# Moving the second batch's causal output projection, and identity products in the opening

## The diff under test

The second batch's projection no longer runs in its own slots 4 to 7. The four extra slots do its steps 0 to 3 (pairs 0 to 3), and pairs 4 to 7 become eight pieces `causal_out(0..7)` of two products each, three and two in local slot 2 and three in local slot 3. They go into one whole bank of the MLP, and one addition, `causal_add`, takes it to the accumulator in local slot 3. The heads' outputs of pairs 4 to 7 therefore get a place of their own, in buffers of other tensors (`late_heads`). `heads_out` in a slot without a step now waits for the low part of the next queries, for a logit, or for the heads before. In slot 1 of the first batch TensorE makes ten identity products at the end of the slot's work.

```diff
@@ -109,10 +109,10 @@
 def y_step(b, p, par):
 
     if p >= 4:
-        return (b, p - 4, par) if has_scores(b) else None
-    if isinstance(b, int) and b == 0:
+        return (b, p - 4, par) if b < B - 1 else None
+    if b == 0:
         return None
-    return (b - 1, p + 4, 1 - par)
+    return (b - 1, p + 4 if b < B else p, 1 - par)
 
 
 def taken(b, p, i, a):
@@ -168,7 +168,15 @@
         nmax = sb("nmax", [P, RING, 2, TT])
         rsum = sb("rsum", [P, RING, 2, TT])
         rinv = sb("rinv", [P, RING, 2, TT])
-        o = sb("o", [P, 4, T])
+        o = sb("o", [P, RING, T])
+        late_heads = w["late_heads"]
+
+        def heads(b, h):
+
+            if b == B - 1 and h >= RING:
+                return late_heads[h - RING]
+            return o[:, h % RING, :]
+
 
         Lf = L[:].rearrange("p r h k -> p (r h k)")
         raw = Lf[:, 6 * LSZ:6 * LSZ + 2 * HD]
@@ -240,7 +248,8 @@
                 eng.wait_ge(sem, HP * B)
 
         w["done_with"] = {"scores": scores_read, "values": values_weighed}
-        w["causal"].update(logits=s_L, turned=s_T, copied=s_C, added=s_Ya, pairs_k=s_k)
+        w["causal"].update(logits=s_L, turned=s_T, copied=s_C, heads_out=s_O, added=s_Ya, x_plus_bo=s_xbo, pairs_k=s_k)
+        w["heads"], w["wo_pairs"] = [heads(B - 1, h) for h in range(HP)], wo
         block = ctx.enter_context(nc.Block())
         xv = x.rearrange("b (t p) d -> p (b t) d", p=P)
 
...
@@ -534,9 +540,13 @@
                     hb, h, _ = tail
                     for a in range(2):
                         act.wait_ge(s_PV[a], at(hb, HP, h + 1))
-                    act.wait_ge(s_Y, at(b, HP, p - 4))
-
-                    nc.scalar.activation(tiles_of(o[:, h % 4, :]), backwards(ps_o), ACT.Copy).then_inc(s_O, 1)
+                    if hb == B - 1 and h < RING:
+                        act.wait_ge(s_Y, HP * hb - HP + 4 + 2 * (h // 2) + 2)
+                    elif h >= RING and hb < B - 1:
+                        act.wait_ge(s_Y, HP * hb + 2 * (h // 2) - 2)
+                    elif h == RING:
+                        act.wait_ge(w["attn"]["w_lo1"], 2)
+                    nc.scalar.activation(tiles_of(heads(hb, h)), backwards(ps_o), ACT.Copy).then_inc(s_O, 1)
 
                 if (b, p) == (B - 1, 6):
                     act.wait_ge(s_V, HP * B)
@@ -792,10 +802,10 @@
                 elif here == (3, 8):
                     q_T(1)
 
-            def keep_busy(n):
+            def keep_busy(n, ps=bank[2]):
 
                 for _ in range(n):
-                    nc.tensor.matmul(bank[2][:, 0:P], ident[:], ident[:], start=True, stop=True)
+                    nc.tensor.matmul(ps[:, 0:P], ident[:], ident[:], start=True, stop=True)
 
             keep_busy(WARM_UP)
             transpose_x(0)
@@ -865,8 +875,12 @@
                         pe.wait_ge(s_Ve, at(hb, HP, 4 if h == 0 else 8))
                     if step is not None:
                         pe.wait_ge(s_Ya, at(step[0], HP, step[1] + 1))
+                    elif lead is not None:
+                        pe.wait_ge(s_ql, at(b, HP, p + 2))
+                    elif has_scores(b):
+                        pe.wait_ge(s_L, taken(b, p, 1, 0))
                     else:
-                        pe.wait_ge(s_ql, at(b, HP, p + 2))
+                        pe.wait_ge(s_O, at(hb, HP, h))
                     for step_, (j, places) in enumerate(((0, ((0, 0), (1, 0))), (1, ((2, 0), (3, 0))),
                                                          (3, ((2, 384), (3, 384))), (2, ((4, 0), (4, 256))))):
                         for f in {0: (0, 1), 1: (2, 3), 3: (), 2: (4,)}[j]:
@@ -890,15 +904,13 @@
                     pe.wait_ge(s_O, min(at(b, HP, p - 2), HP * B))
                     if lead is not None:
                         pe.wait_ge(s_ql, at(b, HP, p + 2))
-                    elif has_scores(b):
-                        pe.wait_ge(s_L, taken(b, p, 1, 0))
-                    else:
-                        pe.wait_ge(s_Ya, at(b, HP, p - 4))
+                    elif b == B and p > 0:
+                        pe.wait_ge(s_Ya, HP * (B - 1) + p)
                     for u in range(2):
                         t = 2 * (j % 2) + u
                         for w in range(2):
                             pr = 2 * g + w
-                            last = nc.tensor.matmul(ps_o[:, u * D:u * D + D], o[:, pr % 4, t * P:t * P + P], wo[:, pr, :],
+                            last = nc.tensor.matmul(ps_o[:, u * D:u * D + D], heads(yb, pr)[:, t * P:t * P + P], wo[:, pr, :],
                                                     start=(w == 0), stop=(w == 1))
                     last.then_inc(s_Y, 1)
 
@@ -957,6 +969,9 @@
                 if early(b, p):
                     pe.wait_ge(s_Ve, p + 1)
                     values_of(item, ps_v0[p])
+                if (b, p) == (0, 1):
+                    pe.wait_ge(s_Ve, 3)
+                    keep_busy(10, ps_v0[0])
                 local(b, p, 7)
                 heads_out()
                 local(b, p, 8)
@@ -1644,6 +1659,14 @@
         nc.vector.tensor_tensor(a, ps_o[:, 0:D], a, ALU.add).then_inc(att["x_out"], 1)
 
     @steps
+    def causal_add(n):
+
+        dve.wait_ge(w["causal"]["x_plus_bo"], B)
+        dve.wait_ge(mlp["causal_out"], 1)
+        a = w["acc"][:, (B - 1) * TT:B * TT, :]
+        nc.vector.tensor_tensor(a, ps_mlp[:].rearrange("p (t d) -> p t d", t=TT), a, ALU.add).then_inc(mlp["causal_added"], 1)
+
+    @steps
     def statistics(p):
 
         hs, stats, mv, ve = w["hs2"][:, p % 2], w["stats"], w["mv"], w["ve"]
@@ -1730,6 +1753,8 @@
             gated(pair(s - 4), 2)
             statistics(pair(s - 3))
             values_out(tile(s - 1, 0))
+            if s == 3:
+                causal_add(0)
             normalise_k(tile(s - 1, 0))
             mlp_add(pair(s - 4))
             mlp_normalise(pair(s - 3))
@@ -1895,6 +1920,19 @@
         bank_written(7, "OT_out")
 
     @steps
+    def causal_out(n):
+
+        t, some = n // 2, range(RING + 2 * (n % 2), RING + 2 * (n % 2) + 2)
+        if n == 0:
+            pe.wait_ge(w["causal"]["heads_out"], HP * B)
+            pe.wait_ge(w["causal"]["added"], HP * B - 4)
+        for h in some:
+            last = nc.tensor.matmul(ps_mlp[:, t * D:t * D + D], w["heads"][h][:, t * P:(t + 1) * P], w["wo_pairs"][:, h, :],
+                                    start=(h == RING), stop=(h == HP - 1))
+        if n == 2 * TT - 1:
+            last.then_inc(mlp["causal_out"], 1)
+
+    @steps
     def project_out(g):
 
         bank_read(7)
@@ -1907,7 +1945,7 @@
     def mlp_T(p):
 
         if p == 0:
-            pe.wait_ge(w["causal"]["added"], HP * B)
+            pe.wait_ge(mlp["causal_added"], 1)
         pe.wait_ge(mlp["hn"], 2 * (p + 1))
         pe.wait_ge(mlp["x_out"], p)
         for t in range(2):
@@ -1980,7 +2018,15 @@
             shift_last(pair(s - 3))
             project_v(tile(s - 1, 0))
             second(pair(s - 4))
+            if s == 2:
+                causal_out(0)
+                causal_out(1)
+                causal_out(2)
             q_T(tile(s - 1, 0))
+            if s == 3:
+                causal_out(5)
+                causal_out(6)
+                causal_out(7)
             project_k(tile(s - 1, 1))
             k_T(tile(s - 1, 0))
             weigh_values(tile(s - 2, 0))
@@ -1999,6 +2045,9 @@
             weigh_values(tile(s - 2, 1))
             q_T(tile(s - 1, 1))
             hidden(pair(s - 3), 0)
+            if s == 2:
+                causal_out(3)
+                causal_out(4)
             input_T(tile(s, 1))
             project_k(tile(s, 0))
     return run, (input_T, k_T, project_k, project_q, project_v, q_T, scores)
...
@@ -2061,6 +2110,7 @@
     w["written"], w["read_by"] = {}, {}
     w["w_two"] = [((c["wv_hi"][:], c["wv_lo"][:]), (c["wk_hi"][:, 0:FI], c["wk_hi"][:, FI:2 * FI]))]
     w["w_raw"].append(sb("w_raw1", [P, 3 * FI])[:])
+    w["late_heads"] = [w["w_raw"][1][:, n * T:n * T + T] for n in range(HP - RING - 1)] + [w["last_heads"]]
     qk_parts, v_parts = sb("wqk1", [P, 2, 2 * FI], F32R), sb("wv1", [P, 2, FI], F32R)
     w["w_two"].append(tuple((parts[:, 0, :], parts[:, 1, :]) for parts in (qk_parts, v_parts)))
 
@@ -2096,7 +2146,7 @@
     two_uses(nc, ctx, w,
              [("v", [P, TT, HD], F32), ("causal_PT", [P, 5, T], F32)],
              [("w1_hi", [P, DEPTH, 2 * HID], F32R), ("w1_lo", [P, DEPTH, 2 * HID], F32R), ("G", [P, 3, 2 * P], F32),
-              ("Hh", [P, 2, 3, 2 * P], F32)])
+              ("Hh", [P, 2, 3, 2 * P], F32), ("last_heads", [P, T], F32)])
 
 
 def rope_constants():
```

More of the change, by code:

```diff
@@ L301, in turn @@
                         load_shifted(sp, c["hs"], xf, t, w["attn"][f"hs{t}"])
-                if not isinstance(b, int) or b < B - 2:
-                    sp.wait_ge(s_Ya, at(b, HP, 2))
-                    sp.dma_start(xb[:, par], xv[:, bass.ds(b * TT + 2 * TT, TT), :]).then_inc(s_x[par], 16)
             for b in range(B):
@@ L2011 @@
```

(2 more changed lines are left out.)

## What the kernel has to compute

```python
x = L0_attn_x                       # (16, 512, 128) f32
xn = _layernorm(x, axis=-1)
# causal attention: 16 heads of 64, relative position bias
q, k, v = heads(xn @ Wq), heads(xn @ Wk), heads(xn @ Wv)
logits = (q @ k.T + causal_mask + pos_bias) / dh
attn = softmax(logits) @ v          # (B, T, 1024)
attn = attn @ Wo + bo
# a transformer of 2 layers on (B, 512, 128): local attention (window 64, 8 heads), then a gated MLP
for l in range(2):
    h = shift_token(y); q, k, v = split(h @ wqkv[l])
    y = y + local_attention(rotary(l2norm(q)), rotary(l2norm(k)), v) @ wo[l]
    h = layernorm(shift_token(y)) @ w1[l] + b1[l]; a, g = split(h)
    y = y + (a * gelu(g)) @ w2[l] + b2[l]
return x + attn + y                 # both start from xn
```

## The kernel as it stood

| | before |
|---|---|
| median of 3 runs | 369.39 us (369.13 to 369.55) |
| the profiled execution | 369.61 us, span 367.8 us on its slowest core, core 2 |
| TensorE matmul busy | 338.7 us (92%) |
| ScalarE busy | 288.0 us (78%) |
| VectorE busy | 266.8 us (73%) |
| GpSimd busy | 237.7 us (65%) |
| chain that ended last | TensorE 57%, VectorE 9%, DMA 8%, issue 7%, GpSimd 7%, ScalarE 6% |

### One profiled run, no edit

How to read it: one execution, slowest core, us unless ns; L and a number is a source line. 1 busy time by engine, 2 the same in 40 slices (tenths; PEclk the granted TensorE clock), 3 DMA queues, 4 the chain that set the end, 5 groups by cost and what they waited for, 6 DMA issues and landing times.

```text
span 367.8 us, 9572 instructions; the slowest of 8 cores (365.1 to 367.8 us)
## 1 busy us (share of the span) xinstructions
PE 338.7 (92%) x3198; PEld 263.5 (72%) x3198; DVE 266.8 (73%) x700; ACT 288.0 (78%) x812; POOL 237.7 (65%) x311
## 2 busy tenths in 40 slices
PE   7879999999999999988998889999999998998695
PEld 6656677777777777656766667777777886776595
DVE  3665786666666666667898988888988988895342
ACT  2398878888888888775578779898989989897841
POOL 1389765483464544557899888688697768764301
PEclk9998999999999999999999999999999999999999
DMA  3896400000000060010003020030201112030100
GB/s 73 194 208 168 124 1 2 3 0 2 3 0 3 0 202 8 4 57 10 10 14 88 8 52 2 17 73 17 58 18 39 34 24 53 14 74 17 31 16 14
DMA packets 24476, 15.93 MB, mean 43 GB/s; under 512 B 13087, under 2 KB 21611, under 8 KB 24427
## 3 DMA queue, kind: packets, MB, share of 16 engines
q1 hardware_dynamic: 24251, 15.25, 17.7%
q10 hardware_dynamic: 176, 0.07, 0.1%
HBM read 9.13 MB, written 0.55 MB: 26 GB/s over the span
## 4 chain that ended last, share of the span: by engine, by line
PE 57%; DVE 9%; DMA 8%; issue 7%; POOL 7%; ACT 6%; SPq 5%; DVEq 0%; POOLq 0%; ACTq 0%
PE banks L877 9%; PE banks L855 8%; PE banks L833 8%; DMA f_hs<-xf 4%; PE banks L738 3%; PE banks L1891 3%; PE banks L740 3%; PE banks L739 3%; PE banks L901 2%; DMA f_causal_L<-in_L_attn_Wv 2%; PE banks L1850 2%; PE banks L1960 2%; PE banks L1857 2%; POOL f_causal_L L1253 2%; POOL f_rn L1273 2%
## 5 line engine op out<-in xcount | busy, mean ns | idle before, releaser
L388 POOL TENSOR_SCALAR f_causal_L<-f_causal_L,rinv 128x128 f32<-128x128 f32 (+3 forms) x128 | 65.3, 533 | 56.0 <-DVE rinv L684 56.0
L494 ACT ACTIVATE f_causal_L<-f_causal_L,nmax 128x256 f32<-128x256 f32 (+3 forms) x128 | 71.1, 559 | 18.5 <-DVE nmax L666 18.4
L666 DVE CUSTOM_DVE_ANT_0 f_causal_L<-banks,f_rows 128x256 f32<-128x256 f32 (+3 forms) x128 | 58.3, 480 | 21.5 <-PE banks L833 21.4
L1422 ACT ACTIVATE f_L<-banks,f_nmax,f_rn 128x128 f32<-128x128 f32 x128 | 57.0, 467 | 3.1 <-DVE f_nmax L1615 3.1
L1253 POOL TENSOR_TENSOR f_causal_L<-f_rows 128x256 f32<-128x256 f32 x64 | 53.3, 857 | 5.9 <-DVE f_rows L1537 5.5
L1273 POOL TENSOR_TENSOR f_rn<-f_ssq,f_mhalf 128x16 f32<-128x16 f32 x16 | 46.6, 2915 | 9.9 <-DVE f_ssq L1589 9.3
L855 PE MATMUL banks<-ident,f_causal_L 128*128 128x128 f32 x320 | 46.7, 278 | 1.5 <-DVE causal_PT L254 1.2
L855 PEld LDWEIGHTS banks<-ident,f_causal_L 128*128 128x128 f32 x320 | 37.3, 143 | 12.5 <-issue 5.9
L877 PE MATMUL banks<-causal_PT,v 128*64 128x512 f32 (+3 forms) x256 | 38.0, 439 | 0.4 <-DVE f_acc L717 0.4
L877 PEld LDWEIGHTS banks<-causal_PT,v 128*64 128x64 f32 x256 | 15.9, 137 | 20.5 <-issue 19.7
L254 ACT ACTIVATE causal_PT<-banks 128x512 f32<-128x512 f32 x48 | 28.3, 590 | 0.4 <-PE banks L855 0.3
(11 more groups left out here) (187 smaller groups left out, 926.8 us busy)
## 6 DMA issues: line engine op xcount, KB each, us to landing
f_causal_L<-f_causal_L SPq DMA_DIRECT2D x28, 128.0 KB, 2.3
f_rows<-bias_rows SPq DMA_DIRECT2D x3, 512.0 KB, 12.9
f_w_raw<-in_L_ffn_wqkv SPq DMA_DIRECT2D x1, 768.0 KB, 4.8
f_rows<-in_L_ffn_wqkv SPq DMA_DIRECT2D x1, 768.0 KB, 7.4
f_w<-in_L_ffn_w SPq DMA_DIRECT2D x2, 341.0 KB
f_acc<-in_L_attn_x SPq DMA_DIRECT2D x2, 256.0 KB, 7.9
f_rows<-bias_rows SPq DMA_DIRECT2D x2, 256.0 KB, 8.3
f_causal_L<-in_L_attn_Wv SPq DMA_DIRECT2D x2, 256.0 KB, 9.2
```

What stands on the lines that cost most here:

```text
L388: nc.gpsimd.tensor_scalar(t, t, rinv[:, h % RING, a, i:i + 1], 1.0, ALU.mult, ALU.mult).then_inc(s_N, 1)
L494: nc.scalar.activation(t, t, ACT.Exp, bias=nmax[:, ep % RING, a, i:i + 1], scale=-1.0, accum_out=rsum[:, ep % RING, a, i:i + 1]).then_inc( ...
L666: nc.vector.tensor_tensor_reduce(out=L[:, p % RING, a, LOFF[i]:LOFF[i] + (i + 1) * P], in0=ps_s[a][i], in1=bias_tab[:, 2 * p + a, T - (i + ...
L1422: nc.scalar.activation(L[:, r, a, k, :], ps_s[a][:, k * P:k * P + P], ACT.Exp, bias=nmax[:, r, a, k:k + 1], scale=rn[:, r, 2 * k + a:2 * k ...
```

## Measured

Run time stayed within half a per cent, down by 0.36%.

The changed kernel took 368.32 us in the median of 22 runs (367.33 to 371.37), the kernel before 369.81 us (368.60 to 372.43) beside it. The ratio is 0.9964, with a 95% interval of 0.9950 to 0.9977, which is 1.3 us less (the two medians lie 1.5 us apart). The forecast was 366.7 us, 2.7 us less: the right side, and twice the size.

What follows compares the result with a forecast made beforehand. The prediction took TensorE to bound the causal slots. From 369.4 us it took 2.0 us for the slots and 1.3 us for the clock and added 0.6 us for the addition: 366.7 us, range 364.8 to 369.0.

Steps and rivals of the forecast that it cites:

- The clock term: Opening, TensorE's wait for the first logits: ten identity products keep the clock up on most cores, 1.3 us on the slowest.
- a half-filled stretch is enough: Opening: products of about 1.1 us fill half the 2.20 us idle time; idle stretches of 1.22 and 1.43 us brought no fall.
- Delay nothing: Opening: the ten identity products, about 1.1 us within 2.20 us of TensorE idle time, delay no other work.
- The slots' term: Second batch's slots 4 to 7, emptied of projection steps of 0.89 us: 0.5 us less a slot, 2.0 us in all.
- copies and exponentials would come to bound the slots: Second batch's slots 4 to 7: they shrink only until copies and exponentials bound them, so 2.0 us, not the full 3.6 us.
- The addition's term: Local slot 3, VectorE: the 512-wide addition takes about 0.7 us before the normalising of the keys; 0.6 us charged.
- The 16 products there: Local slots 2 and 3, TensorE: the moved products mostly fall into idle stretches, the longest 1.43 us; no charge of their own.
- the net of the move: Causal slots and local part together: 2.0 us gained from four emptied slots, less 0.6 us for the addition, 1.4 us.

## Looking back

### Why the prediction was right in its sign and wrong in its size

**The main cause.** The gain of 1.3 us comes from the identity products in the opening. With them alone the kernel took 368.09 us, a ratio to before of 0.9965 (0.9951 to 0.9979), and the whole change has 0.9964 (0.9950 to 0.9977). With the move of the projection alone it took 369.37 us, a ratio of 1.0004 (0.9988 to 1.0020). The forecast had been 1.3 us for the identity products and 1.4 us for the move: 2.0 us from four emptied slots, less 0.6 us for the added operation on VectorE.

**How they act.** Before the third scores of the first batch TensorE idled 2.0 to 2.2 us for the first logits. On five of eight cores of the trace the clock went to its lower level (1.2 GHz) behind that, and the slot took 10.84 us in place of 9.33 us: 1.5 us for each core that fell. In the six traces of kernels with the products none of 48 cores fell there. The granted clock in the traces is either 0.5 or 1.0 and nothing between. The Trainium skill ("TensorE: Matmul & The Clock Gate", section "What's actually happening") gives two levels, 1.2 and 2.4 GHz, and says that the window in which TensorE's activity is watched runs freely and isn't reset when a kernel starts. The traces agree with the two levels, and the second is in line with what they show: one program, with nearly the same idle stretch on every core, fell on five cores and not on three. One thing more differs in the traces. Near 310 us TensorE waited 0.8 to 1.3 us for a load of shifted inputs (`hs`) on ten of the 16 cores with the opening unfilled, some of which had not fallen, and never over 0.65 us on the 48 with it filled. Whether that hangs on the falls, and how much of the 1.3 us it is, is not shown.

**The clock term, forecast at 1.3 us, was right in size, in part by luck.** It measured 1.3 us by the slowest core. The reasons beside it were partly wrong. I said that ten products take 1.1 us and fill half the stretch; they took 2.39 us, because each is two instructions, and filled all of it. The trace of the kernel before had a row of the same kind, eight products in 16 instructions, that gives the right price:

```profile
355.43 1.95 PE L1968 MATMUL banks<-ident 128*128 128x128 f32 x16
```

So the argument that a half-filled stretch is enough, since the clock outlasts idle stretches of 1.22 and 1.43 us, was never tried there. "Delay nothing" was also slightly wrong: from the second to the third scores the cores took 6.69 to 6.77 us where most took 6.55 us before.

**The slots' term, forecast at 2.0 us, was about right for a core.** The four emptied slots became 1.7 us shorter together: nothing in the first, 0.42 and 0.44 us in the middle ones, 0.84 us in the last. The prediction had said that copies and exponentials would come to bound the slots, and in the first one that is shown: there TensorE idled 0.78 us at the end, while the next keys' copy waited in ScalarE's queue behind an exponential. With that copy one exponential sooner, this slot shrank by 0.38 us, and the slots behind gave it back. What bounds the other three was not taken apart. The Trainium skill (same page, section "Architectural detail: the array is 16× 32×32, not 1× 128×128") says that ScalarE and VectorE take their work strictly in order, which this experiment agrees with.

**The addition's term, forecast at 0.6 us, was nearly right where it was looked for.** Local tiles 2 to 5 took 31.41 us with the addition and 30.75 us without it: 0.66 us. The 16 products there cost nothing, as forecast; with them and without the addition the stretch was no longer than the 30.90 us of the kernel that has neither.

**What failed is the net of the move, put at 1.4 us.** Beside the filled opening it shows no gain in the time (368.32 us with both, 368.09 us with the identity products alone), and alone none either. The step that failed is the sum of the slots' gain and the local part's cost, which had no other term. Two losses were missing. Between the last causal slot and the local scores of tile 2 another 0.41 us were given back; which wait takes them was not taken apart. And from the local scores of tile 11 to those of tile 12 the cores lost 0.1 us with the move alone (10.00 against 9.90 us by the median) and 0.4 us in the changed kernel (10.26 against 9.89 us with the identity products alone). VectorE paused 0.53 us ahead of one operation there in place of 0.17 us, on all 32 traced cores with the addition and on none of the 32 without it; how much of the loss is this pause's was not measured by itself. Of the 1.7 us that the slots gave, 0.8 us were left at tile 5, and 0.3 us at the last local scores (0.6 us where both idle places are filled).

**A core's gain was also taken for the kernel's.** The time is that of the slowest of eight cores, and cores differ by their falls: the median span before was 365.2 us without a fall, 366.5 us with one and 367.7 us with two. In all of 35 runs of the kernel before, the slowest core had fallen at least once. With the opening filled, 27% of the changed kernel's cores still fell (in the traces always in a second place, near 343 us, where TensorE is busy half to two thirds of the time), and the slowest core of a run had fallen in 16 of 22. Such a late fall costs 1.4 us (31.96 against 30.60 us from the last local scores to the end), and this sits on top of whatever the move gives. In the profiled run of the changed kernel the slowest core had not fallen, but its second scores began about 1 us later than any other core's.

**What the move is worth is bracketed, not settled.** With both idle places filled, where next to no core falls (one of 136), it is 0.8 us: 367.70 against 368.49 us, and 365.2 against 365.8 us by the median core. With the opening unfilled it was nothing: cores with equal numbers of falls ended 0.1 to 0.5 us sooner than before, but 15% of them fell twice, against 9% before, and a core that had fallen twice was the slowest in 10 of 11 runs, against 12 of 35. Whether the earlier schedule makes the second fall likelier or this was chance stays open. With only the opening filled, 368.32 us with the move and 368.09 us without can't be told apart.

### What to carry to other kernels

In a program on eight cores, look at each core's clock before believing the chain of the slowest one: here a fall that hit some cores set the time in nearly every run, and a saving that every core makes can hide behind it. Fill an idle stretch of TensorE that is followed by a fall with dummy products, but size them by a row of the same kind: 4.7 us of them in 2.6 us of idle time cost 0.84 us on every core late in this kernel. When work is taken from the busiest engine of a slot, add up the next engine's queue first, and then follow the gain to the end: here the four slots gave 1.7 of 3.6 us, and most of that was lost again behind them.

### What the runs showed of the hardware that was not expected

- Whether a core falls behind the same idle stretch differs from core to core and run to run: five of eight cores at the opening in one trace, four of eight in another of the same opening, and near 343 us six of 48 cores over six traces in which the late stretch wasn't filled.
- An f32 identity product of 128 columns is two instructions and took 0.24 us (2.39 us for ten), so twice what I had read off the rows of transposes.
- VectorE paused 0.53 us in place of 0.17 us ahead of one `bn_aggr` near 297 us on every core of each kernel that has one addition more, some 85 us earlier. Without that addition a pause of 0.23 us stood two operations further on. What makes the pause is not known.
- A wait on a value that arrives through two other engines was shown as "issue": 0.78 us, which became 0.39 us when ScalarE's order changed.
